# Walking the image stage of a conv and resample kernel by two pairs of channels at a time

### What does this kernel compute?

```python
# layer 0, per image: 3x3 stride-2 grouped conv (512 -> 256 channels), k-means of the
# channels, a two-part Gaussian mixture, one gate per cluster; then
pre_up = gate[:, :, None, None] * x + x
up = jnp.repeat(pre_up, 2, axis=1) * w_up[None, :, None, None]
return _bilinear_up_x2(up) + sx                       # 8 x 512 x 128 x 128
# layer 1, on every 128 x 128 channel image
out = input + bias[None, :, None, None]
out = _sep_upfirdn(out, upf, UP, 1, UP_PAD)           # 12 taps, 128 -> 256, both axes
out = jax.nn.leaky_relu(out, NEG_SLOPE) * FLRELU_SCALE
out = _sep_upfirdn(out, down_filter, 1, DOWN, DOWN_PAD)   # 256 -> 128, both axes
```

### What was edited?

TensorE takes pairs a and a+1 in one step: `first_up(a)`, `first_up(a+1)`, `first_down(a-2)`, `first_down(a-1)`, `lin` where one is due, `second_up(a)`, `second_down(a-2)`, `second_up(a+1)`, `second_down(a-1)`. `first_up` alternates between banks 0 and 7, the halves of `second_up` go round banks 1, 2 and 6, and `lin` shares bank 5 with `second_down`, with two new waits for that. ScalarE and VectorE run the same instructions in an order to match. No instruction of computation is added or removed.

```diff
--- before.py
+++ after.py
@@ -815,7 +815,7 @@
                 d2_mm = sem("d2_mm")
                 res_ready = sem("res_ready")
 
-                u1_acc, u2_acc, d1_acc, d2_acc, lin_acc = bank[0], bank[1:3], bank[3:5], bank[5][:, 0:2 * W], bank[6]
+                u1_acc, u2_acc, d1_acc, d2_acc, lin_acc = [bank[0], bank[7]], [bank[1], bank[2], bank[6]], bank[3:5], bank[5][:, 0:2 * W], bank[5]
 
                 images = x_own.rearrange("c h w -> h c w")
                 results = out.rearrange("c h w -> h c w")
@@ -921,6 +921,8 @@
                         pe.wait_ge(low_loaded[q % 2], 16 * (q // 2 + 1))
                         if q >= 1:
                             pe.wait_ge(lin_out, q)
+                        if q >= 2:
+                            pe.wait_ge(res_ready, IN_PAIRS * (q - 1) - 2)
                         pe.matmul(lin_acc[:], const("lin"), low[q % 2][:].rearrange("p c w -> p (c w)"),
                                   start=True, stop=True).then_inc(lin_mm, 1)
 
@@ -947,21 +949,21 @@
 
                     def first_up(u):
                         pe.wait_ge(x_low, u + 1)
-                        if u >= 1:
-                            pe.wait_ge(u1_low, u)
+                        if u >= 2:
+                            pe.wait_ge(u1_low, u - 1)
                         for i in range(2):
                             for n, (part, filt) in enumerate(((x_h, up_h), (x_h, up_l), (x_l, up_h))):
-                                mm = pe.matmul(u1_acc[:, i * UH:(i + 1) * UH], part[u % 3][:, i, :], filt[:], start=(n == 0), stop=(n == 2))
+                                mm = pe.matmul(u1_acc[u % 2][:, i * UH:(i + 1) * UH], part[u % 3][:, i, :], filt[:], start=(n == 0), stop=(n == 2))
                         mm.then_inc(u1_mm, 1)
 
                     def second_up(u):
                         pe.wait_ge(u1_low, u + 1)
                         for k in range(2):
-                            if u >= 1:
-
-                                pe.wait_ge(leaky_out, 2 * (u - 1) + k + 1)
+                            if 2 * u + k >= 3:
+
+                                pe.wait_ge(leaky_out, 2 * u + k - 2)
                             for n, (filt, part) in enumerate(((up_h, up1_h), (up_h, up1_l), (up_l, up1_h))):
-                                mm = pe.matmul(u2_acc[k][:], filt[:, k * P:(k + 1) * P], part[u % 2][:], start=(n == 0), stop=(n == 2))
+                                mm = pe.matmul(u2_acc[(2 * u + k) % 3][:], filt[:, k * P:(k + 1) * P], part[u % 2][:], start=(n == 0), stop=(n == 2))
                             mm.then_inc(u2_mm, 1)
 
                     def first_down(u):
@@ -981,23 +983,31 @@
                         pe.wait_ge(d1_low, u + 1)
                         if u >= 1:
                             pe.wait_ge(res_ready, u)
+                        if (u + 2) % IN_PAIRS == 0 and (u + 2) // IN_PAIRS + 1 < BLOCKS:
+                            pe.wait_ge(lin_out, (u + 2) // IN_PAIRS + 2)
                         for j in range(2):
                             for n, (filt, part) in enumerate(((down_h, dn1_h), (down_h, dn1_l), (down_l, dn1_h))):
                                 mm = pe.matmul(d2_acc, filt[:, j, :], part[u % 3][:, j, :], start=(j == n == 0), stop=(j == 1 and n == 2))
                         mm.then_inc(d2_mm, 1)
 
 
-                    for u in range(PAIRS + 2):
-                        if u < PAIRS:
-                            first_up(u)
-                        if 1 <= u <= PAIRS:
-                            first_down(u - 1)
-                        if u % IN_PAIRS == 0 and u // IN_PAIRS + 1 < BLOCKS:
-                            lin(u // IN_PAIRS + 1)
-                        if u < PAIRS:
-                            second_up(u)
-                        if u >= 2:
-                            second_down(u - 2)
+                    for a in range(0, PAIRS + 2, 2):
+                        if a < PAIRS:
+                            first_up(a)
+                            first_up(a + 1)
+                        if a >= 2:
+                            first_down(a - 2)
+                            first_down(a - 1)
+                        if a % IN_PAIRS == 0 and a // IN_PAIRS + 1 < BLOCKS:
+                            lin(a // IN_PAIRS + 1)
+                        if a < PAIRS:
+                            second_up(a)
+                        if a >= 2:
+                            second_down(a - 2)
+                        if a < PAIRS:
+                            second_up(a + 1)
+                        if a >= 2:
+                            second_down(a - 1)
 
                 @block.scalar
                 def _(act):
@@ -1025,7 +1035,7 @@
                         act.wait_ge(u1_mm, u + 1)
                         if u >= 2:
                             act.wait_ge(u2_mm, 2 * (u - 1))
-                        nc.scalar.activation(up1_h[u % 2][:], u1_acc[:], ACT.Copy).then_inc(u1_high, 1)
+                        nc.scalar.activation(up1_h[u % 2][:], u1_acc[u % 2][:], ACT.Copy).then_inc(u1_high, 1)
 
                     def high_part(u):
                         act.wait_ge(x_summed, u + 1)
@@ -1044,7 +1054,7 @@
                             act.wait_ge(u2_mm, 2 * u + k + 1)
                             if u >= 1:
                                 act.wait_ge(leaky_out, 2 * (u - 1) + k + 1)
-                            nc.scalar.activation(slope_t[k][:], u2_acc[k][:], ACT.Copy, scale=SLOPE * GAIN).then_inc(slope_out, 1)
+                            nc.scalar.activation(slope_t[k][:], u2_acc[(2 * u + k) % 3][:], ACT.Copy, scale=SLOPE * GAIN).then_inc(slope_out, 1)
 
                     def result(u):
                         s, n = divmod(u, OUT_PAIRS)
@@ -1055,19 +1065,28 @@
 
                     for u in range(2):
                         high_part(u)
-                    for u in range(PAIRS + 2):
-                        if u < PAIRS:
-                            up1_high(u)
-                        if 1 <= u <= PAIRS:
-                            dn1_high(u - 1)
-                        if u % IN_PAIRS == 0 and u // IN_PAIRS + 1 < BLOCKS:
-                            lin_copy(u // IN_PAIRS + 1)
-                        if u < PAIRS:
-                            slope(u)
-                        if u + 2 < PAIRS:
-                            high_part(u + 2)
-                        if u >= 2:
-                            result(u - 2)
+                    for a in range(0, PAIRS + 2, 2):
+                        if a < PAIRS:
+                            up1_high(a)
+                            up1_high(a + 1)
+                        if a >= 2:
+                            dn1_high(a - 2)
+                        if a + 2 < PAIRS:
+                            high_part(a + 2)
+                        if a >= 2:
+                            dn1_high(a - 1)
+                        if a % IN_PAIRS == 0 and a // IN_PAIRS + 1 < BLOCKS:
+                            lin_copy(a // IN_PAIRS + 1)
+                        if a < PAIRS:
+                            slope(a)
+                        if a + 3 < PAIRS:
+                            high_part(a + 3)
+                        if a >= 2:
+                            result(a - 2)
+                        if a < PAIRS:
+                            slope(a + 1)
+                        if a >= 2:
+                            result(a - 1)
 
                 @block.vector
                 def _(v):
@@ -1190,14 +1209,14 @@
                             v.wait_ge(d1_mm, u - 1)
                         for k in range(2):
                             v.wait_ge(slope_out, 2 * u + k + 1)
-                            v.scalar_tensor_tensor(out=leaky[u % 2][k][:].rearrange("p i h -> p (i h)"), in0=u2_acc[k][:],
+                            v.scalar_tensor_tensor(out=leaky[u % 2][k][:].rearrange("p i h -> p (i h)"), in0=u2_acc[(2 * u + k) % 3][:],
                                                    scalar=GAIN, in1=slope_t[k][:], op0=ALU.mult, op1=ALU.max).then_inc(leaky_out, 1)
 
                     def up1_low(u):
                         v.wait_ge(u1_high, u + 1)
                         if u >= 2:
                             v.wait_ge(u2_mm, 2 * (u - 1))
-                        v.tensor_tensor(up1_l[u % 2][:], u1_acc[:], up1_h[u % 2][:].bitcast(F32), ALU.subtract).then_inc(u1_low, 1)
+                        v.tensor_tensor(up1_l[u % 2][:], u1_acc[u % 2][:], up1_h[u % 2][:].bitcast(F32), ALU.subtract).then_inc(u1_low, 1)
 
                     def dn1_low(u):
                         v.wait_ge(d1_high, u + 1)
@@ -1208,15 +1227,21 @@
 
                     for u in range(2):
                         add_up(u)
-                    for u in range(PAIRS + 1):
-                        if u < PAIRS:
-                            up1_low(u)
-                        if u + 2 < PAIRS:
-                            add_up(u + 2)
-                        if u < PAIRS:
-                            bend(u)
```

(17 more changed lines are left out.)

### What does the profiler show before the change?

One profiled execution on the slowest core, in us unless ns is written; L12 is line 12 of the kernel. 1 busy time (PEld: TensorE's weight loads), 2 busy tenths in 40 slices (PEclk: granted clock), 3 DMA queues, 4 the chain that ended last, 5 costly groups with the idle time before them and its releaser, 6 DMA issues.

```text
span 1568.8 us, 32013 instructions; the slowest of 8 cores (1563.8 to 1568.8 us)
## 1 busy us (share of the span) xinstructions
PE 1429.6 (91%) x11547; PEld 1232.2 (79%) x11547; DVE 975.8 (62%) x2059; ACT 823.8 (53%) x1683; POOL 618.6 (39%) x967
## 2 busy tenths in 40 slices
PE   3997994109999999999999999999999999999998
PEld 1455432008999999999999999999999999999998
DVE  1224414876666666666666666666666666666675
ACT  0110011105666666666666666666666666666665
POOL 2630000105444444444444444444444444444441
PEclk9997997559999999999999999999999999999999
DMA  9997696001222222222222222222222222222111
GB/s 283 329 332 257 208 342 197 0 0 44 58 58 58 58 58 58 58 61 69 58 58 58 58 58 58 58 58 58 58 61 68 66 67 72 59 58 58 32 28 41
DMA packets 112411, 145.94 MB, mean 93 GB/s; under 512 B 20608, under 2 KB 86144, under 8 KB 104064
## 3 DMA queue, kind: packets, MB, share of 16 engines
q1 hardware_dynamic: 112256, 143.90, 31.0%
HBM read 106.14 MB, written 37.75 MB: 92 GB/s over the span
## 4 chain that ended last, share of the span: by engine, by line
PE 77%; issue 3%; DVE 3%; ACT 0%; POOL 0%; DVEq 0%; POOLq 0%
PE bank L976 29%; PE twin L954 12%; PE bank L986 12%; PE bank L964 11%; PE twin L964 11%; PE bank L924 2%; DVE prod L1131 0%; DVE maha L1118 0%; DVE sums L1135 0%; DVE wdiff L1114 0%; ACT sq L1013 0%; DVE diff L1105 0%; PE bank L941 0%; POOL lift L897 0%; DVE top L1129 0%
## 5 line engine op out<-in xcount | busy, mean ns | idle before, releaser
L976 PE MATMUL bank<-down_t,leaky 128*128 128x128 f32 x4096 | 498.4, 275 | 0.2 <-DVE leaky L1193 0.2
L976 PEld LDWEIGHTS bank<-down_t,leaky 128*128 128x128 f32 x4096 | 478.9, 191 | 0.7 <-DVE leaky L1193 0.4
L904 POOL TENSOR_TENSOR x_l<-x_sum,x_h 128x256 fp32r<-128x256 f32 x256 | 188.0, 734 | 674.2 <-ACT x_h L1034 674.2
L1193 DVE SCALAR_TENSOR_TENSOR leaky<-twin,slope_t 128x512 f32<-128x512 f32 x256 | 177.1, 692 | 344.7 <-ACT slope_t L1047 344.7
L1040 ACT ACTIVATE dn_h<-bank 128x512 fp32r<-128x512 f32 x256 | 153.4, 599 | 304.7 <-PE bank L976 304.7
L1200 DVE TENSOR_TENSOR up_l<-twin,up_h 128x512 fp32r<-128x512 f32 x256 | 177.1, 692 | 36.7 <-ACT up_h L1028 3.7
L1028 ACT ACTIVATE up_h<-twin 128x512 fp32r<-128x512 f32 x256 | 153.2, 598 | 64.4 <-PE twin L954 64.4
L1184 DVE SCALAR_TENSOR_TENSOR x_sum<-lift,coef,img 128x128 f32<-128x128 f32 x512 | 181.8, 395 | 0.0
L1193 DVE SCALAR_TENSOR_TENSOR leaky<-bank,slope_t 128x512 f32<-128x512 f32 x256 | 177.2, 692 | 0.0
L1206 DVE TENSOR_TENSOR dn_l<-bank,dn_h 128x512 fp32r<-128x512 f32 x256 | 174.3, 681 | 1.6 <-ACT dn_h L1040 1.6
L1047 ACT ACTIVATE slope_t<-bank 128x512 f32<-128x512 f32 x256 | 153.4, 599 | 27.1
(11 more groups left out here) (218 smaller groups left out, 2307.6 us busy)
## 6 DMA issues: line engine op xcount, KB each, us to landing
rows<-in_x_first SPq DMA_DIRECT2D x32, 1024.0 KB, 23.3
rows<-in_x_own SPq DMA_DIRECT2D x32, 1024.0 KB, 15.7
out<-res SPq DMA_DIRECT2D x64, 512.0 KB, 3.5
conv_dram<-own_px SPq DMA_DIRECT2D x8, 512.0 KB, 16.7
low<-conv_dram SPq DMA_DIRECT2D x32, 128.0 KB, 4.0
img<-in_x_own SPq DMA_DIRECT2D x32, 0.5 KB, 7.0
cst<-in_consts SPq DMA_DIRECT2D x1, 447.0 KB, 4.8
filter_at<-in_consts SPq DMA_DIRECT2D x1, 256.0 KB, 18.2
```

The lines of the kernel that those rows point to most:

```text
L904: nc.gpsimd.tensor_tensor(x_l[u % 3][:], x_sum[u % 3][:], x_h[u % 3][:].bitcast(F32), ALU.subtract).then_inc(x_low, 1)
L976: mm = pe.matmul(d1_acc[u % 2][:, at:at + W], leaky[u % 2][k][:, i, j * P:(j + 1) * P], down_t[:, k, :], start=(k == j == i == 0), stop=(k ...
L1193: v.scalar_tensor_tensor(out=leaky[u % 2][k][:].rearrange("p i h -> p (i h)"), in0=u2_acc[k][:], scalar=GAIN, in1=slope_t[k][:], op0=ALU.m ...
```

### How long did it take before?

| What | Value |
|---|---|
| median of 3 runs | 1569.99 us (1567.69 to 1603.6) |
| profiled execution, its own time | 1570.98 us |
| its span, slowest core (all cores) | 1568.8 us (1563.8 to 1568.8) |
| TensorE matmul busy | 1429.6 us, 91% |
| VectorE busy | 975.8 us, 62% |
| ScalarE busy | 823.8 us, 53% |
| GpSimd busy | 618.6 us, 39% |

### What happened to the run time?

New time over old: 1.0015, so close to no change.

The kernel after takes 1571.39 us (median of 23 runs) and the kernel before 1569.18 us beside it; the ratio is 1.0015, with a 95% interval of 1.0008 to 1.0022. That is 2.4 us more (0.0015 of 1569 us), a difference that is real and small.

A forecast was written before the change was run, and what follows sets the result against it. The prediction took the image stage to be bound by TensorE's own issue rate, not a wait. Its terms summed as 1570 + 2 - 1 = 1571 us, with 1552 to 1582 us in 8 of 10 cases.

The forecast's parts named there:

- the prediction's base of 1570 us: Whole kernel: the starting figure of the forecast, to which 2 us were added and from which 1 us was taken.
- Nothing to collect in the handover from first_up to second_up: Steady state, low part to second_up: already covered by first_down, 0 us per pair; at most 0.09 us, 23 us in all.
- The start: Stage's start: second_up(0) waits behind first_up(1), about 1.4 us more, and lin; entered as 2 us more.
- The end: Stage's end: first_down(254) covers the last bend, about 1 us less.
- The sum: Whole kernel: 1570 + 2 - 1 = 1571 us.
- The risk at the third bank: Bank reused within one step, some 0.4 us spare; missed by 0.3 us per double step: 1608 us; over 2% slower: 0.04.

### Why was the prediction right, and which terms were off?

**The cause of the measured outcome.** The change relaxes a wait that TensorE never had. TensorE issues matmul behind matmul for 200.00 of 200 us in both orders, at a granted clock of 1.00, and the number and shape of matmuls is the same, so 250 pairs of the steady part take 1176.94 us before and 1176.27 us after. A busy row can hide a wait of a tenth of a microsecond, so the test is this one: with the subtraction that forms the low part cut to half its columns, and so done earlier, the kernel before took 1568.87 us (ratio 1.0004, 0.9987 to 1.0022). The 2.4 us that the change does cost come from the start of the stage, which is 3.27 us longer; TensorE now idles there for 2.30 us. Predicted were 1571 us, measured 1571.39 us. That they lie 0.4 us apart is in part luck: the prediction's base of 1570 us is 0.8 us above the later median of the kernel before, and its small terms were off by more than that, as the next paragraphs show.

**Nothing to collect in the handover from first_up to second_up: right.** The prediction left open that up to 0.09 us per pair was a wait, worth 23 us. There was none; there was slack, of 0.10 us. It was measured by putting a further VectorE instruction into that chain of the kernel before: where it delayed the low part by 0.34 us the period grew by 0.24 us, where it delayed it by 0.85 us, by 0.74 us, and the kernel went to 1685.19 us, while the kernel after took the same instruction at 1575.16 us. The prediction's reading that `second_up` takes over 0.43 us behind the low part came from the chain view; in the timeline its weights are loaded 0.15 us behind it, which fits the slack measured. The Trainium skill says in its page "Perfetto Trace Analysis", section "Optimization Strategies", that the engines to optimize are those for which the matmul engine is idle. By that rule the change has no target here, and the trace agrees: the 200 us window has no idle time on TensorE.

**The start: right in sign, too small in size.** The prediction put the start at 2 us more, since `second_up(0)` would wait behind `first_up(1)`, for 0.69 + 0.70 us, and behind `lin`. It measured 3.27 us, and the working was wrong. The 0.69 and 0.70 us are the halves of `second_up`; a `first_up` is 0.71 us. `lin` stood ahead of `second_up(0)` in the old order too. And a step that is only moved forward costs nothing; what costs is TensorE's idle time. It waits 1.85 us until GpSimd delivers the low part of pair 1 and 0.45 us at pair 3, where the kernel before has no wait. The other 1.0 us is the lower clock, an estimate from the spacing of the matmuls that still run at it: the first 512-column matmul of 0.39 us, at a granted clock of 1.00, comes 9.1 us after the first matmul of the stage, before 4.8 us. With pairs 0 and 1 alone walked in the old order this stretch was 0.74 us shorter (19.73 us against 20.47 us) and at the full clock early; what was left of its excess, 2.53 us, was idle time again (1.50 us for VectorE and 1.08 us for GpSimd). Its time of 1570.32 us can't be told from either kernel, but in the profiles the stage took 1210.81 to 1211.48 us on its eight cores, between the kernel before (1209.32 to 1209.84 us) and the kernel after (1211.72 to 1211.81 us).

**The end: right in sign, too large.** About 1 us less was predicted; 13.27 us against 13.68 us for the same work is 0.41 us less. The wait for the last `bend` that it removes was 0.16 us; the other 0.25 us are not explained.

**The sum.** Predicted were +2 - 1 = +1 us; the traces give +3.27 us at the start, -0.67 us in the 250 pairs between and -0.41 us at the end, +2.19 us together, and the runs 2.4 us. The three terms are of one profiled core of each kernel; the whole stage is 2.20 us longer in the mean of all eight. The 0.67 us, which the prediction had at nothing, are not explained.

**The risk at the third bank: not met, and sized about right.** In the new order the last half of `second_up` reuses a bank that VectorE has read in the same double step, and the prediction counted 0.4 us between the two. In the timeline after, VectorE's maximum (`leaky`) ends at 1011.72 + 0.67 = 1012.39 us and that half begins at 1012.71 us, 0.32 us later. With half of `first_down` left out this wait did come: the order of after took 1464.37 us, with VectorE busy for 173 of 200 us, where 0.89 us less in each of 256 pairs would have given about 1343 us.

**What the change is good for.** It buys latency, 2.7 us of slack in place of 0.10 us. In the one case that was run with less work for TensorE it paid: with half of `first_down` left out the old order took 1527.66 us and the new one 1464.37 us.

### What carries over to other kernels?

Before deeper buffering or a new order of steps, look whether the bounding engine is ever idle in the steady part, and whether its period is the sum of its own pieces. If it is never idle and the sum fits, more slack in a handover brings next to nothing, however thin the slack looks. Here the deeper pipeline was paid for once, at the start, where nothing is there yet to fill the gaps; with 128 double steps that is 0.15%, with few steps it would count. Matmul ends are modelled, so a busy row can hide a short wait. The cheap test of a suspected wait is to shorten the chain behind it, even with wrong data; lengthening it tells how much slack there was.

### What did the runs show that was not expected?

**VectorE slows where it meets GpSimd.** The rows of `x_sum` on the pages; first of the kernel before, then of the kernel after:

```profile
L1184 DVE SCALAR_TENSOR_TENSOR x_sum<-lift,coef,img 128x128 f32<-128x128 f32 x512 | 181.8, 395 | 0.0
```

```profile
L1203 DVE SCALAR_TENSOR_TENSOR x_sum<-lift,coef,img 128x128 f32<-128x128 f32 x512 | 286.2, 600 | 0.0
```

The same 512 instructions take 395 ns on average before and 600 ns after. In the timeline of the kernel after:

```profile
1007.75 0.60 DVE L1203 SCALAR_TENSOR_TENSOR x_sum<-lift,coef,img 128x128 f32<-128x128 f32 x2
...
1009.54 1.66 DVE L1203 SCALAR_TENSOR_TENSOR x_sum<-lift,coef,img 128x128 f32<-128x128 f32 x2
...
1009.96 1.09 POOL L878 TENSOR_TENSOR img<-img,bias_all 128x512 f32<-128x512 f32 x1
```

Two of them together take 0.60 us while GpSimd is idle, and 1.66 us while GpSimd does its low part, from 1009.28 us, and then its bias addition; the new order puts them side by side in every double step. An added subtraction of 256 columns took 0.43 us and 0.94 us in the same way. VectorE's subtraction for the low part (`up_l`), which has one input in PSUM, stayed at 0.69 us beside the bias addition in the kernel before (1002.37 and 1002.00 us). No run took GpSimd's work away, so the cause is read from these overlaps. This is 104 us more work for VectorE that costs nothing as long as TensorE bounds. It was on the chain of the kernel with half of `first_down` left out (24.0% of it from 1000 to 1010 us); that it alone kept that kernel at 1464 us was not tested. The Trainium skill says in "GPSIMD Engine Reference", section "Specifications", that GpSimd's SBUF interfaces are shared with VectorE, with contention for VectorE instructions that have two SBUF inputs; the trace agrees, with these numbers.

**The matmul pace with a weight load each.** A 512-column matmul of `second_up` follows the last one after 0.23 us (1003.27, 1003.50, 1003.73, 1003.96 us in the kernel after), one of 256 columns after 0.12 us, at a granted clock of 1.00. For an isolated 512-column matmul the Trainium skill has in "TensorE: Matmul & The Clock Gate", section "Back-to-back issue gap", the formula N / 2.4 + 2.5, by which 215.8 ns is the estimate. For a sustained stream with weight loads the Trainium skill has about 131 ns in the same section. The trace is 7% above the first and does not agree with the second; the measurement decides.
